# The copy of the gathered rows' transpose moves from ScalarE's list of work to VectorE's

## The diff under test

ScalarE no longer copies the transposed rows out of PSUM. VectorE does, in the same step of the phase, behind its clamp and its row maximum of that step and ahead of the next step's clamp and row maximum. The semaphore that tells of the copy (xet_ready) and those who wait for it are as they were.

```diff
@@ ScalarE, phase @@
                     if s == 0 and exists(it, w - 1):
                         shared(it, w - 1, SB)
-                    if s == 2 and exists(it, w):
-                        o = aux_task(it, w, TR)
-                        act.activation(XET[:, :, :].rearrange("p c m -> p (c m)"), o[:, 0:D], ACT.Copy)\
-                            .then_inc(xet_ready, 1)
                     if s == 4 and exists(it, w):
                         shared(it, w, SA)
@@ VectorE @@
+            def turn_rows(it, k):
+
+                b, before = aux(it, k, TR)
+                dve.wait_ge(aux_ready[b], before + 1)
+                dve.tensor_copy(XET[:, :, :].rearrange("p c m -> p (c m)"), PSB[:, AUX + b, 0:D]).then_inc(xet_ready, 1)
+
             def turn_shift(it, k):
@@ VectorE, phase @@
                     if s == 0 and exists(it, k - 1):
                         clamp(it, k - 1, NQ - 1)
+                    if s == 2 and exists(it, w):
+                        turn_rows(it, w)
                     if s == 3 and exists(it, k - 1):
                         evacuate_heads(it, k - 1)
```

## The program it belongs to

```python
xn = _layernorm(x)
s = attention(xn)             # per head: softmax(q k^T * scale + slope * rel, causal), floored at 1e-10, times v
g = silu(ffn(xn))             # ffn: y = (silu(buf @ w_gate) * (buf @ w_up)) @ w_down for each expert's rows, + shared
x = x + s * g
```

## Baseline

| what | value |
| --- | --- |
| median of the runs | 652.96 us |
| the profiled execution: time, span | 650.15 us, 648.5 us |
| TensorE (PE) busy | 567.2 us (87%) |
| VectorE (DVE) busy | 478.6 us (74%) |
| ScalarE (ACT) busy | 451.1 us (70%) |
| chain that ended last, by engine | PE 49%, ACT 19%, issue 12%, DVE 9%, DMA 5%, SPq 5% |
| longest wait of a busy engine: VectorE's row maxima for PE's first pass (L738) | 56.5 us |
| PE's weight loads of the second pass (L760) for ScalarE's exponentials (L1023) | 39.5 us, 96 times, longest 1.1 us |

### Its profile

How to read it: one execution, slowest core, us unless ns; L and a number is a source line. 1 busy time by engine, 2 the same in 40 slices (tenths; PEclk the granted TensorE clock), 3 DMA queues, 4 the chain that set the end, 5 groups by cost and what they waited for, 6 DMA issues and landing times.

```text
span 648.5 us, 17287 instructions
## 1 busy us (share of the span) xinstructions
PE 567.2 (87%) x4583; PEld 385.9 (60%) x4584; DVE 478.6 (74%) x1070; ACT 451.1 (70%) x1049; POOL 263.0 (41%) x628
## 2 busy tenths in 40 slices
PE   1698578788999999899999999999999999999666
PEld 1594237465666666666666666666666666666344
DVE  6998945467677768877886788678777877786356
ACT  2331664368787878888888888788878888887340
POOL 7630000224553455445644543554455445532300
PEclk9869879589999999999999999999999999999698
DMA  8991356533344434433443353343434333420574
GB/s 252 175 265 37 118 167 187 147 91 73 89 88 101 94 89 103 111 88 84 99 91 89 89 109 88 90 102 91 103 93 102 84 90 84 81 44 13 156 228 157
DMA packets 80657, 72.00 MB, mean 111 GB/s; under 512 B 18098, under 2 KB 71028, under 8 KB 80628
## 3 DMA queue, kind: packets, MB, share of 16 engines
q1 hardware_dynamic: 72580, 60.91, 34.5%
q0 software_dynamic: 8048, 10.75, 10.7%
HBM read 48.34 MB, written 23.07 MB: 110 GB/s over the span
## 4 chain that ended last, share of the span: by engine, by line
PE 49%; ACT 19%; issue 12%; DVE 9%; DMA 5%; SPq 5%; ACTq 1%; POOL 0%; POOLq 0%; DVEq 0%
ACT PSB L1014 10%; PE PSB L870 7%; PE PSB L764 6%; PE PSB L738 5%; ACT PB L1023 5%; PE PSB L786 5%; PE PSB L783 4%; PE PSB L841 4%; PE PSB L862 3%; PE PSB L760 3%; SPq L489 2%; PE PSB L892 2%; PE PSB L823 2%; PE PSB L734 2%; PE PSB L639 2%
## 5 line engine op out<-in xcount | busy, mean ns | idle before, releaser
L1274 DVE TENSOR_REDUCE NEGM<-PSB 128x1 f32<-128x1024 f32 (+7 forms) x256 | 192.3, 752 | 57.6 <-PE PSB L738 56.5
L1014 ACT ACTIVATE PSB<-PSB,NEGM 128x1024 f32<-128x1024 f32 (+7 forms) x256 | 183.5, 717 | 36.8 <-DVE NEGM L1274 36.6
L1023 ACT ACTIVATE PB<-PSB 128x128 f32<-128x128 f32 (+7 forms) x256 | 166.8, 653 | 40.6 <-PE PSB L764 38.8
L1280 DVE TENSOR_SCALAR PB<-PB 128x128 f32<-128x128 f32 (+7 forms) x256 | 114.4, 456 | 50.5 <-ACT PB L1023 49.3
L738 PE MATMUL PSB<-STACKS 111*128 111x512 bf16 (+3 forms) x384 | 106.7, 333 | 0.0
L764 PE MATMUL PSB<-STACKS 111*128 111x512 bf16 (+3 forms) x384 | 105.4, 330 | 0.0
L760 PE MATMUL PSB<-MK,IDB 128*128 128x128 bf16 x256 | 57.9, 226 | 25.0 <-ACT PSB L1014 16.5
L783 PE MATMUL PSB<-PB,VH 128*32 128x256 f32 x640 | 69.4, 390 | 0.0
L1576 POOL DMA_INDIRECT moe_rows<-YE,IDX x32 | 56.7, 1771 | 29.5 <-issue 29.5
L760 PEld LDWEIGHTS PSB<-MK,IDB 128*128 128x128 bf16 x256 | 24.6, 96 | 67.3 <-ACT PB L1023 39.5
L734 PE MATMUL PSB<-MQ,IDB 128*128 128x128 bf16 x256 | 58.5, 228 | 1.0 <-ACT UL L1001 0.5
(11 more groups left out here) (194 smaller groups left out, 1167.4 us busy)
## 6 DMA issues: line engine op xcount, KB each, us to landing
STACKS<-q_parts SPq DMA_DIRECT2D x192, 32.0 KB, 1.8
STACKS<-k_parts SPq DMA_DIRECT2D x192, 32.0 KB, 1.8
WGU<-in_L_ffn_w_gate_dram SPq DMA_DIRECT2D x32, 176.0 KB
WGU<-in_L_ffn_w_up_dram SPq DMA_DIRECT2D x32, 176.0 KB
WDS<-in_L_ffn_w_down_dram SPq DMA_DIRECT2D x32, 176.0 KB
q_parts<-PB SPq DMA_DIRECT2D x8, 384.0 KB, 2.6
XN<-in_L_attn_qkv_dram SPq DMA_DIRECT2D x4, 512.0 KB, 5.5
moe_rows<-XN SPq DMA_DIRECT2D x1, 2048.0 KB, 9.4
```

The lines of the kernel that those rows point to most:

```text
L1014: act.activation(sc, sc, ACT.Exp, bias=NEGM[:, par, i:i + 1], accum_out=LSUM[:, par, i:i + 1]).then_inc(exp1_done, 1)
L1023: act.activation(PB[:, k % 2, prob_offset(s):prob_offset(s) + (s + 1) * P], psf[:, base:base + (s + 1) * P], ACT.Exp).then_inc(exp2_done, 1)
L1274: dve.tensor_reduce(NEGM[:, par, i:i + 1], psf[:, base:base + (i + 1) * P], AX_X, ALU.max, negate=True).then_inc(max_ready, 1)
L1280: dve.tensor_scalar(p, p, FLOOR, 0.0, ALU.subtract, ALU.max).then_inc(clamp_done, 1)
```

## Forecast, written ahead of the run

ScalarE's gapless exponentials were taken to bound the middle steps in three of four kinds of phases. Saving 6.5 to 9 us over 24 phases, taken as 7 us off 652.96 us, gave 646.0 us, range 641.5 to 651.0 us.

## On the chip

Faster: a run takes 0.83% less time than it did.

The kernel after takes 644.16 us (median of 8 runs, 643.46 to 648.45); the kernel before took 649.8 us beside it (median of 8, 648.01 to 653.91). The ratio is 0.9917 with a 95% interval of 0.9889 to 0.9945: faster by 5.6 us, or 0.8%. The range of 641.5 to 651.0 us held it; the gain lies within 1%, which had a chance of 0.41, and the interval reaches to 1.1%.

What follows compares the result with a forecast made beforehand.

Steps and rivals of the forecast that it cites:

- VectorE takes the copy for nothing: On VectorE ahead of the next clamp: the copy, priced at 0.47 us, fits into about 0.6 us left of a 0.93 us gap.
- The fear that the copy would delay the next row maximum: On VectorE, if its gap is filled in most phases: 0.2 us lost net in 32 phases, about 659 us.
- Nothing in the fourth kind of phase: Where the shared expert's down product is made, the chain runs over TensorE without a copy: no gain expected.
- The gain of 0.27 to 0.38 us a phase: On ScalarE in 24 phases of 32: each saves that much without the copy, 6.5 to 9 us in all.
- the pieces of the chain: ScalarE's copy in the chain that ended last, in three of four kinds of phases: 0.38, 0.38 and 0.27 us.
- a waiting engine in this stretch: TensorE in the middle steps waits 1.11 us for ScalarE's exponentials, and that wait takes up the gain.

## Afterwards

### Why the prediction was nearly right

**The main cause.** The kernel became 5.6 us faster (644.16 against 649.8 us) because ScalarE's list of work sets the pace in steps 1 to 4 (counted from 0) of three phases in four (a phase is the eight steps of one attention unit), and a copy of 0.38 us left that list. ScalarE's next exponential then starts 0.27 us sooner, and TensorE, which stood waiting for it, goes on sooner. With ScalarE's copy made twice instead, the distance between the starts of the first-pass exponentials of the second and the fourth step grew from 2.97 to 3.24 us and the kernel became slower by 4.0 us; with the copy gone from ScalarE the distance fell to 2.80 us.

**VectorE takes the copy for nothing: right.** The prediction held that 0.47 us would fit into VectorE's idle time ahead of the third clamp, with the exponential ending 0.3 us sooner. The copy took 0.415 us (median of 32), and VectorE still waited 0.32 us behind it. Cut to one column it left the distance at 2.80 us, and made twice it left it at 2.80 us too. The fear that the copy would delay the next row maximum, with 659 us, did not come true.

**Nothing in the fourth kind of phase: right.** Where TensorE makes the shared down product a phase took 16.22 to 16.24 us before and after, in all five that were compared.

**The gain of 0.27 to 0.38 us a phase: the upper end was mis-sized.** The prediction took the pieces of the chain as the price of the copy. ScalarE starts an instruction before the one in front has ended; from start to start the copy cost 0.26 us (317.17 to 317.43 us in the trace of before), not 0.38 us. The lower end, 0.27 us, is what ScalarE gained; it stood there as the shortest piece of the chain and not as a time from start to start, so that it fits is luck. The Trainium skill, page "ScalarE: Activation LUTs", section "What ACT_TABLE_LOAD costs", says that back-to-back activations overlap by about 93 ns and that one with immediate scale and bias takes 186 ns and 0.833 ns per column, by which a copy of 256 columns is an estimated 399 ns; the trace comes near it with 381 ns and an overlap of 0.12 us.

**Not all of that arrives: the term that was left out.** Of 0.27 us, 0.17 us are left at the first-pass exponential of the fourth step. TensorE, which the prediction had as a waiting engine in this stretch, makes the shared gate product in step 2 (counted from 0), and the two score blocks of the fourth step stand behind it: the first-pass block, whose row maxima VectorE takes for a later unit, and the second-pass block, which ScalarE turns into the present unit's probabilities. Before the change VectorE's row maximum of the first-pass block started right behind the clamp, 0.28 us after the clamp's start (303.50 less 303.22). With the clamp sooner it starts 0.44 us after (300.55 less 300.11), as the block is done (300.51 us), and the exponential that needs it loses 0.10 us: it starts 0.57 us behind the second-pass exponential in front of it, not 0.47 us. With half of the gate product left out the block is done sooner, the row maximum follows the clamp after 0.32 us (299.52 less 299.20), and the distance falls to 2.71 us, the whole gain. The second-pass block took nothing: it too came 0.20 us sooner there, and its exponential still started 2.23 us behind that of the second step, as with the whole product. With the first-pass block moved into the middle of the gate product the row maximum started 0.11 us sooner, but the second-pass block ended 0.11 us later and its exponential started 0.10 us later, so that the distance stayed at 2.83 us. Over the phases from unit 8 on, 3.48 us came off in the 18 that have a gate product, 0.19 us each; that makes 4.6 us in 24, where the prediction took 7 us.

**The time itself.** 646.0 us were predicted from a median of 652.96 us over three runs; over eight runs the kernel before takes 649.8 us, so the starting point was 3.2 us high and the gain 1.4 us too large. The two errors partly cancel: that 646.0 us lies within 2 us of the measured 644.16 us is in part luck. The chance of 0.53 for over 1% rested on the price of 0.27 to 0.38 us; with 0.19 us in 24 phases it should have gone to "within 1%". About 1 us of the 5.6 us lies outside these 4.6 us. It is not clear of noise, since the interval of the ratio is 3.6 to 7.2 us, and it is not explained: the first phases vary more between profiles than the change is worth (the very first took 16.26 us before and 17.86 us after, though the change takes work off it).

### What to carry to other kernels

Price an instruction that is to leave a full engine by the time from its start to the next one's start, not by its own length, and look which waits of the other engines end close behind the one to be shortened, since the gain stops there: here a block that TensorE finished later than the shortened list could use it took 0.1 of 0.27 us. An idle gap on the engine that takes the work over is worth more than its busy share says: here VectorE was the second-busiest engine, at 74%, and took two copies in that gap with no change in the distance. Before a block is moved ahead on TensorE, look what fills the wait that it would then meet: here that was the very product that seemed to be in the way, and the kernel with the block ahead of it took 653.01 us, 0.35 us a phase more than the kernel after (346.21 less 339.93 us over the 18 phases with a gate product).

### What the runs showed of the hardware

ScalarE's copy of 256 fp32 columns out of PSUM took 0.38 us and cost 0.26 to 0.27 us from its start to the next instruction's, in a list that stood full. VectorE's copy of the same columns took 412 to 416 ns in all 32 units. In the phase shown ScalarE's exponentials read PSUM beside it and took 0.97 and 0.49 us, against 0.97 and 0.50 us in the kernel before, so it did not lengthen them; no row shown here has VectorE's copy alone. One column took 0.15 us where 256 took 0.41 us, so about 1 ns a column and some 0.15 us for the rest, an estimate from these two.
